# Natural x of the large rows by TensorE transposes, and another order of degree chunks and tail steps, in a two-layer graph network on 8 cores

## The chip, the cores and the metric

The kernel runs on the 8 cores of one Trainium2 chip. Every core works on its own 512 rows of the result and there is no exchange between cores. The metric is the device time of the slowest core, in microseconds. The changed kernel is timed against the kernel shown here.

## The reference, cut to what matters

```python
# x (4096, 256), adj (4096, 4096) of 0 and 1, symmetric, ones on the diagonal
def layer0(x):                       # graph convolution
    A = adj != 0
    return A @ (x @ W + b) / A.sum(0)[:, None]
def layer1(x):                       # attention inside graphs of 64 rows, over the first 2048 rows
    mask = same_graph
    a = where(mask, (x Wq' + bq) @ (x Wk' + bk)' / 16, 0)
    scores = (a + adj + adj) * where(mask, 1, -1e6)
    return (softmax(scores) * mask) @ (x Wv' + bv)
x = layernorm(x + layer0(x))
x = layernorm(x + layer1(x))
```

The program takes ptr as regular or goes to a general branch, which these inputs don't take. The attention is over the rows of x as they come out of the first layer norm, so every core needs those for the whole upper half (2048 rows, the "large" rows, which for a core are put in an order that begins with its own) and for its own 256 rows of the other half (the "small" rows).

## The kernel before, in words

**Layout.** Rows of x come in 8 groups of 512 (4 tiles of 128): groups 0 to 3 are the large rows, 4 to 7 the small ones. Group g is loaded turned (features on the partitions, `x_t`), because `x @ W` wants it so. The large rows are then loaded a second time in natural form (`x`), into the tile `xk`, since the residual `x + layer0` is made row by row. `xk` first holds the turned groups 0 to 3, so the natural load waits until the last turned group has been split (`xt_lo_ready`, L432).

**Hidden stage** (to about 39 us). For each group: ScalarE rounds turned x to a high part (`xT_hi`), VectorE makes the low part (`xT_lo`, L1170), TensorE multiplies in three passes (`hidden(g)`, 24 products, L609), VectorE adds the bias out of PSUM (`hsum`), ScalarE rounds that to `hid` high (L973), GpSimd subtracts for the low part (L501). Buffers are two deep. From the fifth group on VectorE also makes the first 0/1 tiles of the adjacency (`at`, L1178) between these steps.

**Stream of chunks.** The adjacency comes in 61 chunks, mostly of 1 MB, through five buffers `raw` (SyncE issues the load of chunk n when chunk n-5 has been used up, in the order of the list `STREAM`). There are four kinds. A *product* chunk (r, g) is compared with zero into one of three buffers `at`, and TensorE multiplies it with the hidden rows of group g into the sums of row group r (`layer0_products`, 32 products, L679); buffer `at` is free after the third product before. A *degree* chunk (r, g) only counts edges for the column sums. *Own* chunks give the products of the small rows, and *natural* chunks feed the softmax outside of the graph. ScalarE counts edges of all chunks with g up to 4 (L1005), four sums of 128x512 to a chunk (two where g is 4), strictly in the order of the list, and a degree chunk's buffer is free only once it has been counted. VectorE takes the chunks in the order of the list too. Chunks carry their place in the list here: chunk 22 is product (1, 7), chunk 26 was product (3, 3), chunk 30 is product (2, 0), chunk 32 is product (2, 2). Products of r = 1 stand at places 12 to 22, mixed with three degree chunks.

**Between.** After chunk 32 VectorE makes the residual and statistics of row group 0 (L1251 to L1267), then `at` of chunk 33, then normalises group 0 and makes the residual of group 1, then `at` of chunk 34 (product (2, 4), which TensorE takes behind the transposes of the normalised keys). For the residual it waits for the counts of the columns, for the sums that ScalarE took from PSUM (`take_sums`), and for the natural x.

**Tail** (from about 200 us). Own degree chunks D5, D6, D7 (places 52 to 54) are counted by VectorE (L1235). `softmax_large` makes the last scores, takes their row maximum (L1398) and multiplies it by -2 into the bias of the exponential (L1400). ScalarE makes the exponentials in eight pieces `exp_inside(c, e)` (L1042); TensorE turns the probabilities (L761), ScalarE rounds them to `pT_hi` (L1047), VectorE makes the low part `pT_lo` (`probs_lo(i)`, L1303), TensorE multiplies with the keys (`weighted_keys(i)`, L774). Between those VectorE makes the residual and norm of the small rows, and minima of the natural chunks. GpSimd makes the low parts of the keys (`kn`, L545) at that time.

## Time and profile before

| | us |
|---|---|
| three runs | 259.13, 258.67, 255.21 (median 258.67) |
| profiled execution | 258.65 |
| span of its slowest core (core 5) | 256.8 |
| spans of the eight cores | 251.7 to 256.8 |
| TensorE matmul busy | 229.2 |
| VectorE, ScalarE, GpSimd busy | 164.1, 147.7, 51.5 |
| loads and stores | 71.54 MB, 279 GB/s on average |

The span runs from the first to the last instruction of a core; the execution's time is 1.85 us longer. Rows are of core 5. A busy time says how long instructions of an engine ran, not that they set the end. For that the rows of waits (what an engine waited for) and the chain (each step followed back to what released it) are read.

### The profile page before, as it was taken

The numbers are of one execution on the slowest core, as the hardware profiler recorded it, in microseconds if no ns is written. First come the engines' busy times: TensorE is split into PE (matmuls) and PEld (weight loads), VectorE is DVE, ScalarE is ACT, GpSimd is POOL, SyncE is SP. The second block draws the span as 40 slices with busy tenths as digits, with TensorE's granted clock in tenths as the row PEclk, the third lists the DMA queues.
The fourth block names the chain that finished last, engine by engine and source line by source line (L and its number), as shares of the span: only waits on it lengthen the run. The fifth ranks groups of instructions, "written<-read, shape, count | busy, mean of one in ns | idle before, by whom it ended". The sixth has DMA issues, their size and how long they took to land.

```text
span 256.8 us, 4539 instructions; the slowest of 8 cores (251.7 to 256.8 us)
## 1 busy us (share of the span) xinstructions
PE 229.2 (89%) x1742; PEld 222.8 (87%) x1742; DVE 164.1 (64%) x296; ACT 147.7 (58%) x377; POOL 51.5 (20%) x56
## 2 busy tenths in 40 slices
PE   7999969999999999999959999997999976999900
PEld 7999959999999999999959999896999864999900
DVE  2378894527541184334337888756686949898994
ACT  2376527944799358069887438625460529595730
POOL 1049999000000000000000330001101492020011
PEclk9999999999989999999988999999799997797985
DMA  6999999999999996999999999999969999540002
GB/s 134 293 332 341 304 321 272 328 336 347 337 347 339 339 320 212 305 327 324 346 350 341 300 369 330 347 347 345 347 176 328 267 284 328 221 156 9 5 5 84
DMA packets 14342, 71.54 MB, mean 279 GB/s; under 512 B 1382, under 2 KB 4714, under 8 KB 7274
## 3 DMA queue, kind: packets, MB, share of 16 engines
q1 hardware_dynamic: 14314, 71.18, 83.9%
q8 instruction: 16, 0.26, 0.4%
q14 instruction: 12, 0.10, 0.1%
HBM read 70.65 MB, written 0.52 MB: 277 GB/s over the span
## 4 chain that ended last, share of the span: by engine, by line
PE 56%; DVE 19%; DMA 8%; ACT 7%; issue 4%; POOL 4%; SPq 1%; DVEq 0%; POOLq 0%; ACTq 0%
PE ps L679 30%; PE ps L609 10%; DMA raw<-in_adj_t 8%; PE ps L695 5%; ACT counted_edges L1005 5%; PE ps L774 4%; PE ps L616 3%; DVE xk L1261 2%; DVE xk L1281 2%; DVE xstats L1264 2%; DVE least L1244 2%; DVE at L1178 1%; POOL hid L501 1%; DVE xT_lo L1170 1%; DVE raw L1235 1%
## 5 line engine op out<-in xcount | busy, mean ns | idle before, releaser
L679 PE MATMUL ps<-hid,at 128*128 128x256 f32 x1024 | 127.7, 287 | 5.1 <-DVE at L1178 5.1
L679 PEld LDWEIGHTS ps<-hid,at 128*128 128x128 f32 x1024 | 126.4, 196 | 6.0 <-DVE at L1178 3.1
L1178 DVE TENSOR_SCALAR at<-raw 128x2048 fp32r<-128x2048 f32 x32 | 41.3, 1291 | 47.8 <-DMA raw<-in_adj_t 23.9
L1005 ACT ACTIVATE counted_edges<-at 128x512 uint8<-128x512 f32 x72 | 44.6, 624 | 21.6 <-DVE at L1178 20.6
L1005 ACT ACTIVATE counted_edges<-raw 128x512 uint8<-128x512 f32 x66 | 40.8, 620 | 21.8 <-DVE raw L1232 21.3
L538 POOL TENSOR_TENSOR rstd<-xmean,consts 128x4 f32<-128x4 f32 (+1 forms) x5 | 3.7, 733 | 151.0 <-DVE xmean L1267 151.0
L501 POOL TENSOR_TENSOR hid<-hsum,hid 128x512 fp32r<-128x512 f32 x16 | 28.4, 1805 | 14.7 <-ACT hid L973 14.7
L1232 DVE TENSOR_SCALAR raw<-raw 128x2048 f32<-128x2048 f32 (+1 forms) x17 | 20.2, 1191 | 7.6 <-DMA raw<-in_adj_t 7.5
L695 PE MATMUL ps<-hid,own_at 128*128 128x256 f32 x128 | 17.6, 301 | 0.0
L695 PEld LDWEIGHTS ps<-hid,own_at 128*128 128x128 f32 x128 | 17.1, 208 | 0.2
L609 PE MATMUL ps<-w_hi,xT_hi 128*128 128x256 f32 x64 | 13.5, 293 | 3.3 <-DVE xT_lo L1170 3.3
L774 PE MATMUL ps<-pT_hi,kn 128*128 128x256 f32 x64 | 15.6, 329 | 0.3 <-DVE pT_lo L1303 0.3
L973 ACT CAST hid<-hsum 128x512 fp32r<-128x512 f32 x16 | 9.5, 620 | 7.7 <-DVE hsum L1193 7.6
L1005 ACT ACTIVATION_READ_ACCUMULATOR counted_edges<-at 128x1 f32 x72 | 13.7, 190 | 0.0
L1244 DVE TENSOR_REDUCE least<-raw 128x1 f32<-128x2048 f32 x6 | 13.7, 2278 | 0.0
L609 PEld LDWEIGHTS ps<-w_hi,xT_hi 128*128 128x128 f32 x64 | 9.9, 191 | 4.2 <-DVE xT_lo L1170 3.9
L1037 ACT ACTIVATE raw<-raw,ebias 128x2048 f32<-128x2048 f32 x6 | 12.1, 2015 | 2.4 <-DVE ebias L1246 2.4
L774 PEld LDWEIGHTS ps<-pT_hi,kn 128*128 128x128 f32 x64 | 12.6, 229 | 0.7 <-DVE pT_lo L1303 0.7
L609 PE MATMUL ps<-w_lo,xT_hi 128*128 128x256 f32 x64 | 12.9, 283 | 0.0
L609 PE MATMUL ps<-w_hi,xT_lo 128*128 128x256 f32 x64 | 12.9, 282 | 0.0
L1005 ACT ACTIVATION_READ_ACCUMULATOR counted_edges<-raw 128x1 f32 x66 | 12.4, 188 | 0.0
L1193 DVE TENSOR_TENSOR hsum<-ps,b0b 128x512 f32<-128x512 f32 x16 | 10.4, 680 | 1.4 <-POOL hid L501 1.3
(190 smaller groups left out, 294.6 us busy)
## 6 DMA issues: line engine op xcount, KB each, us to landing
raw<-in_adj_t SPq DMA_DIRECT2D x49, 1024.0 KB, 12.9
raw<-in_adj_own SPq DMA_DIRECT2D x6, 1024.0 KB, 9.4
raw<-in_adj_t SPq DMA_DIRECT2D x6, 512.0 KB, 10.5
xk<-in_x_t SPq DMA_DIRECT2D x4, 512.0 KB, 6.2
xk<-in_x SPq DMA_DIRECT2D x4, 512.0 KB, 6.8
sc<-in_adj_own SPq DMA_DIRECT2D x4, 512.0 KB, 10.3
xt_spare<-in_x_t SPq DMA_DIRECT2D x3, 512.0 KB, 13.1
xt_last<-in_x_t SPq DMA_DIRECT2D x1, 512.0 KB, 17.1
```

The source lines that it names most:

```text
L501: nc.gpsimd.tensor_tensor(hid[:, t:t + 2, F:2 * F], hsum[:, g % 2, 2 * h:2 * h + 2, :], hid[:, t:t + 2, 0:F].bitcast(F32), ALU.subtract).t ...
L609: last = nc.tensor.matmul(out_, stationary(a, k), moving(b, k), start=(i == 0), stop=(i == len(passes) - 1))
L679: last = nc.tensor.matmul(ps[:, bank + t // 2, (t % 2) * F:(t % 2 + 1) * F], at[:, k % AT, q, t * P:(t + 1) * P], hid[:, GT * g + q, half ...
L695: last = nc.tensor.matmul(ps[:, OWN_BANK, u * F:(u + 1) * F], own_at[:, t + q, u * P:(u + 1) * P], hid[:, GT * group + q, half * F:(half + ...
L774: last = nc.tensor.matmul(ps[:, U_BANK, f * QW:(f + 1) * QW], a, b[:, i % PT, h * QW:(h + 1) * QW], start=(t == 0 and f == 0 and n == 0), ...
L973: nc.scalar.copy(hid[:, t:t + 2, 0:F], hsum[:, g % 2, 2 * h:2 * h + 2, :]).then_inc(hid_hi_ready, 1)
L1005: last = nc.scalar.activation(counted_edges[:, q, :], edges[:, q, :], ACT.Copy, accum_out=degp[:, GT * g + q, r:r + 1])
L1037: nc.scalar.activation(item, item, ACT.Exp, scale=2 * NEG, bias=ebias[:, j:j + 1], accum_out=zpart[:, j:j + 1]).then_inc(outside_done, 1)
L1178: ts(at[:, k % AT], raw[:, n % RAW], 0.0, None, ALU.not_equal).then_inc(at_ready, 1)
L1193: tt(hsum[:, g % 2, 2 * h:2 * h + 2, :], ps[:, bank, :].rearrange("p (t f) -> p t f", f=F), b0b[:, None, :].to_broadcast((P, 2, F)), ALU.a ...
L1232: ts(tiles, tiles, 0.0, None, ALU.not_equal).then_inc(degree_edges, 1)
L1244: nc.vector.tensor_reduce(least[:, j:j + 1], item, AX.X, ALU.min).then_inc(least_ready, 1)
```

## The change

Four edits.

- The four loads of natural x for the large rows go. TensorE makes natural x by transposing the turned x that is already there: `turn_x(g)`, 8 transposes of 128x128, behind `hidden(g + 1)`, into the four PSUM banks that the hidden stage leaves free. ScalarE copies them into `xk` over the turned x: `take_turned(g)`, two copies of 128x512, behind the rounding of turned group g + 4. Waits on `x_loaded` become waits on `x_turned`. SyncE no longer waits for `xt_lo_ready` before chunk 5.
- Degree chunks (5 to 7, 1) alternate with product chunks (3, 1) to (3, 3) instead of following them. Places 24 to 29 were product, product, product, degree, degree, degree; they are degree, product, degree, product, degree, product.
- In the tail `softmax_large` comes after the second own degree chunk instead of the first, `probs_lo(0)` ahead of the residual of the small rows, and `pT_hi` of the first turned probabilities ahead of the fourth exponential.
- The two biases (-2 times a maximum, 128x2) are made by ScalarE instead of VectorE.

```diff
-    STREAM += mixed(chunk("product", 1, range(GROUPS)), degrees_of(0)) + chunk("product", 3, LARGE)
-    STREAM += degrees_of(1) + chunk("product", 2, range(DG + 2)) + degrees_of(2)
+    STREAM += mixed(chunk("product", 1, range(GROUPS)), degrees_of(0)) + mixed(chunk("product", 3, LARGE), degrees_of(1))
+    STREAM += chunk("product", 2, range(DG + 2)) + degrees_of(2)
...
+        def turned_bank(g, pair):
+            return (1, 3)[pair] if g % 2 == 0 else (0, 2)[pair]
...
-                    if n == RAW:
-
-                        sp.wait_ge(xt_lo_ready, GROUPS)
-                        for group in LARGE:
-                            sp.dma_start(xk[:, GT * group:GT * (group + 1), :], x[group]).then_inc(x_loaded, 16)
...
+            def turn_x(g):
+
+                if g == 1:
+                    pe.wait_ge(vectors_ready, 1)
+                    pe.wait_ge(weights_products, 1)
+                if g >= 2:
+                    pe.wait_ge(x_turned, 2 * (g - 1))
+                for q in range(GT):
+                    for k in range(KT):
+                        last = nc.tensor.transpose(
+                            ps[:, turned_bank(g, q // 2), (q % 2) * F + k * P:(q % 2) * F + (k + 1) * P],
+                            xt_in(g)[:, k, q * P:(q + 1) * P], ident[:])
+                last.then_inc(x_turned_ps, 1)
...
             for g in range(1, GROUPS):
                 hidden(g)
+                if g <= DG:
+                    turn_x(g - 1)
...
                 if k == 0:
                     pe.wait_ge(vectors_ready, 1)
+                    pe.wait_ge(x_turned, 2 * DG)
...
+            def take_turned(g):
+
+                act.wait_ge(x_turned_ps, g + 1)
+                for pair in range(2):
+                    t = GT * g + 2 * pair
+                    nc.scalar.copy(xk[:, t:t + 2, :], ps[:, turned_bank(g, pair), :].rearrange("p (t f) -> p t f", f=F)
+                                   ).then_inc(x_turned, 1)
...
                 if g + 2 < GROUPS:
                     xt_hi(g + 2)
+                if 2 <= g < DG + 2:
+                    take_turned(g - 2)
...
                 def small_exps():
+                    act.wait_ge(smax_step, 1)
+                    nc.scalar.mul(bias[:, QT:2 * QT], mx[:, QT:2 * QT], -2.0).then_inc(bias_ready, 1)
...
+                act.wait_ge(max_step, 1)
+                nc.scalar.mul(bias[:, 0:QT], mx[:, 0:QT], -2.0).then_inc(bias_ready, 1)
                 act.wait_ge(bias_ready, 1)
-                for c in range(2):
-                    for e in range(QT):
-                        exp_inside(c, e)
+                exp_inside(0, 0)
+                exp_inside(0, 1)
+                exp_inside(1, 0)
                 for i in range(2 * DG):
...
                     hi(pT_hi[:, i % PT, :], ps[:, PT_BANK[i % PT], :], pT_ps, i + 1, pT_hi_ready)
+                    if i == 0:
+                        exp_inside(1, 1)
...
-                        dve.wait_ge(x_loaded, 16 * DG)
+                        dve.wait_ge(x_turned, 2 * DG)
...
-                    if item == ("degree", DG + 1, DG):
+                    if item == ("degree", DG + 2, DG):
                         softmax_large()
+                probs_lo(0)
                 dve.wait_ge(counted, len(COUNTED))
...
-                probs_lo(0)
                 probs_lo(1)
```

The order on ScalarE in the hidden stage, from the rounding of turned group 4 on. Before:

```order
L961 CAST xT_hi<-xt_spare 128x1024 [waits hid_done,xt_loaded4]
L973 CAST hid<-hsum 128x2x256 [waits hsum_ready] x2
L961 CAST xT_hi<-xt_spare 128x1024 [waits hid_done,xt_loaded5]
L973 CAST hid<-hsum 128x2x256 [waits hsum_ready] x2
L961 CAST xT_hi<-xt_spare 128x1024 [waits hid_done,xt_loaded6]
```

The same place now:

```order
L977 CAST xT_hi<-xt_spare 128x1024 [waits hid_done,xt_loaded4]
L996 COPY xk<-ps 128x512 [waits x_turned_ps]
L996 COPY xk<-ps 128x512
L989 CAST hid<-hsum 128x2x256 [waits hsum_ready] x2
L977 CAST xT_hi<-xt_spare 128x1024 [waits hid_done,xt_loaded5]
L996 COPY xk<-ps 128x512 [waits x_turned_ps]
L996 COPY xk<-ps 128x512
```

Two copies stand between the rounding of a turned group and the rounding of hidden rows, for four groups.

The order on VectorE from chunk 23 (product (3, 0)) to chunk 31 (`at<-raw` is a product chunk, `raw<-raw` a degree chunk). Before:

```order
L1178 TENSOR_SCALAR at<-raw 128x2048 [waits raw_loaded3,counted,at_used]
L1178 TENSOR_SCALAR at<-raw 128x2048 [waits raw_loaded4,counted,at_used]
L1178 TENSOR_SCALAR at<-raw 128x2048 [waits raw_loaded0,counted,at_used]
L1178 TENSOR_SCALAR at<-raw 128x2048 [waits raw_loaded1,counted,at_used]
L1232 TENSOR_SCALAR raw<-raw 128x2048 [waits raw_loaded2]
L1232 TENSOR_SCALAR raw<-raw 128x2048 [waits raw_loaded3]
L1232 TENSOR_SCALAR raw<-raw 128x2048 [waits raw_loaded4]
L1178 TENSOR_SCALAR at<-raw 128x2048 [waits raw_loaded0,counted,at_used]
```

Now:

```order
L1210 TENSOR_SCALAR at<-raw 128x2048 [waits raw_loaded3,counted,at_used]
L1264 TENSOR_SCALAR raw<-raw 128x2048 [waits raw_loaded4]
L1210 TENSOR_SCALAR at<-raw 128x2048 [waits raw_loaded0,counted,at_used]
L1264 TENSOR_SCALAR raw<-raw 128x2048 [waits raw_loaded1]
L1210 TENSOR_SCALAR at<-raw 128x2048 [waits raw_loaded2,counted,at_used]
L1264 TENSOR_SCALAR raw<-raw 128x2048 [waits raw_loaded3]
L1210 TENSOR_SCALAR at<-raw 128x2048 [waits raw_loaded4,counted,at_used]
L1210 TENSOR_SCALAR at<-raw 128x2048 [waits raw_loaded0,counted,at_used]
```

Product (3, 3) moves from the fourth to the seventh of these; product (2, 0) stays the eighth.

The order on VectorE in the tail, from own degree chunk D5. Before:

```order
L1235 TENSOR_SCALAR raw,degp<-raw 128x512 [waits raw_loaded2]
L1235 TENSOR_SCALAR raw,degp<-raw 128x512
L1309 ISA sc,mx4<-ps,sc 128x512 [waits s_ps]
...
L1398 TENSOR_REDUCE softmax<-mx4 128x2 [waits scores]
L1400 TENSOR_SCALAR softmax<-softmax 128x2 [waits max_step]
L1235 TENSOR_SCALAR raw,degp<-raw 128x512 [waits raw_loaded3]
...
L1235 TENSOR_SCALAR raw,degp<-raw 128x512 [waits raw_loaded4]
...
L1251 TENSOR_REDUCE deg<-degp 128x2 [waits own_counted,counted]
...
L1267 BN_AGGR xmean<-xstats 128x2 [waits stats_ready] x2
L1303 TENSOR_TENSOR pT_lo<-ps,pT_hi 128x512 [waits pT_hi_ready] x2
```

Now:

```order
L1267 TENSOR_SCALAR raw,degp<-raw 128x512 [waits raw_loaded2]
L1267 TENSOR_SCALAR raw,degp<-raw 128x512
L1267 TENSOR_SCALAR raw,degp<-raw 128x512 [waits raw_loaded3]
...
L1341 ISA sc,mx4<-ps,sc 128x512 [waits s_ps]
...
L1430 TENSOR_REDUCE softmax<-mx4 128x2 [waits scores]
L1267 TENSOR_SCALAR raw,degp<-raw 128x512 [waits raw_loaded4]
...
L1335 TENSOR_TENSOR pT_lo<-ps,pT_hi 128x512 [waits pT_hi_ready]
L1283 TENSOR_REDUCE deg<-degp 128x2 [waits own_counted,counted]
...
L1299 BN_AGGR xmean<-xstats 128x2 [waits stats_ready] x2
L1335 TENSOR_TENSOR pT_lo<-ps,pT_hi 128x512 [waits pT_hi_ready]
```

The multiplication behind the maximum is gone from VectorE, one own degree chunk stands ahead of the scores, and the first `pT_lo` ahead of the residual.

## Rows read from the trace of the kernel before

**Rows 1.** The page's first line.
```profile
span 256.8 us, 4539 instructions; the slowest of 8 cores (251.7 to 256.8 us)
```
**Rows 2.** DMA issues on the page: count, KB each, us to landing.
```profile
xk<-in_x SPq DMA_DIRECT2D x4, 512.0 KB, 6.8
```
**Rows 3.** Waits of TensorE: us in total, times, longest.
```profile
PE ps L679 <- DVE at L1178: 5.1, 4, 2.7
```
**Rows 4.** The chain, in order of time: start, us, what.
```profile
125.20 11.22 DMA raw<-in_adj_t
...
136.54 1.21 DVE at L1178
...
149.87 4.09 PE ps L679 x32
```
**Rows 5.** ScalarE in time: start, us, line, [idle before <-releaser]; chunk 17's count.
```profile
94.72 0.63 ACT L1005 ACTIVATE counted_edges<-raw 128x512 uint8<-128x512 f32 x1 [1.49 <-DVE raw L1232]
...
97.10 0.19 ACT L1005 ACTIVATION_READ_ACCUMULATOR counted_edges<-raw 128x1 f32 x1
```
**Rows 6.** VectorE in time: chunks 15, 22 and 32, and the first residual.
```profile
86.79 1.23 DVE L1178 TENSOR_SCALAR at<-raw 128x2048 fp32r<-128x2048 f32 x1 [8.13 <-PE ps L679]
...
104.31 1.23 DVE L1178 TENSOR_SCALAR at<-raw 128x2048 fp32r<-128x2048 f32 x1 [3.64 <-DMA raw<-in_adj_t]
...
136.54 1.23 DVE L1178 TENSOR_SCALAR at<-raw 128x2048 fp32r<-128x2048 f32 x1 [1.44 <-DMA raw<-in_adj_t]
137.79 0.22 DVE L1251 TENSOR_REDUCE deg<-degp 128x8 f32<-128x64 f32 x1
```
**Rows 7.** Stretches: length, busy by engine, granted clock, DMA share, GB/s.
```profile
96.00:100.00 4.00, 4.00 (x35) 4.00 (x35) 2.64 (x3) 3.85 (x13) 0.00 (x0) 1.00 0.48 154
...
104.00:136.00 32.00, 29.32 (x233) 29.14 (x232) 12.27 (x10) 22.35 (x69) 0.00 (x0) 0.95 0.99 334
...
132.00:136.00 4.00, 4.00 (x24) 4.00 (x23) 1.23 (x1) 2.99 (x11) 0.00 (x0) 0.59 0.99 363
```
**Rows 8.** Hidden stage in time, VectorE, then TensorE at the last group.
```profile
28.13 1.63 DVE L1170 TENSOR_TENSOR xT_lo<-xt_spare,xT_hi 128x1024 fp32r<-128x1024 f32 x1
29.68 2.31 DVE L1178 TENSOR_SCALAR at<-raw 128x2048 fp32r<-128x2048 f32 x1
...
35.51 0.51 PE L609 MATMUL ps<-w_hi,xT_hi 128*128 128x256 f32 x2 [2.55 <-DVE xT_lo L1170]
```
**Rows 9.** Nearest prices: transposes in time and by line, copies, a small multiplication.
```profile
148.58 1.03 PE L726 MATMUL ps<-ident,xk 128*128 128x128 f32 x8
...
L726 PE MATMUL ps<-ident,xk x32: 270/272/328, 148.6 to 202.4; 128*128 128x128 f32 x32
...
L1012 ACT COPY y<-ps 128x512 f32<-128x512 f32 x6 | 3.2, 600 | 4.5 <-PE ps L679 4.5
...
L1106 ACT ACTIVATE zweight<-zweight 128x4 f32<-128x4 f32 x1 | 0.2, 195 | 0.0
```
**Rows 10.** VectorE in time, in the tail.
```profile
210.07 0.16 DVE L1398 TENSOR_REDUCE softmax<-mx 128x2 f32<-128x8 f32 x1
210.27 2.09 DVE L1400 TENSOR_SCALAR softmax<-softmax 128x2 f32<-128x2 f32 x1
...
214.88 0.17 DVE L1251 TENSOR_REDUCE deg<-degp 128x2 f32<-128x16 f32 x1
...
216.95 1.26 DVE L1303 TENSOR_TENSOR pT_lo<-ps,pT_hi 128x512 fp32r<-128x512 f32 x2
```
**Rows 11.** GpSimd, ScalarE and TensorE in time, in the tail.
```profile
202.91 9.42 POOL L545 TENSOR_TENSOR kn<-xk,kn 128x1024 fp32r<-128x1024 f32 x4 [3.18 <-DVE own_at L1227]
...
212.39 0.72 ACT L1042 ACTIVATE sc<-sc,softmax 128x512 f32<-128x512 f32 x1 [4.70 <-DVE softmax L1400]
...
215.23 1.04 ACT L1047 CAST pT_hi<-ps 128x512 fp32r<-128x512 f32 x2
...
213.97 3.38 PE L761 MATMUL ps<-ident,sc 128*128 128x128 f32 x16 [3.43 <-ACT sc L1042]
```

More of the change, by code:

```diff
@@ L241, in gnn_then_graph_attention @@
         xt_loaded = [sem(f"xt_loaded{g}") for g in range(GROUPS)]
-        x_loaded = sem("x_loaded")
+        x_turned_ps = sem("x_turned_ps")
+        x_turned = sem("x_turned")
         vectors_loaded = sem("vectors_loaded")
@@ L1398, in softmax_large @@
                     nc.vector.reduce_max(mx[:, large], mx4[:], AX.X).then_inc(max_step, 1)
-                    dve.wait_ge(max_step, 1)
-                    ts(bias[:, large], mx[:, large], -2.0, None, ALU.mult).then_inc(bias_ready, 1)
                 def degrees_counted(g):
@@ L1487, in _ @@
                 dve.wait_ge(smax_step, 1)
-                ts(bias[:, small], mx[:, small], -2.0, None, ALU.mult).then_inc(bias_ready, 1)
                 outside_natural(3)
```

## The prediction

> **What bounds the kernel now.** I read the page first, then TensorE's waits, the chain in order of time, the timelines of the engines around each link of that chain, and busy time by stretch. The span is 256.8 us [rows 1]; the execution's own time, 258.65, is 1.85 more and equals the median of the runs (258.67), so I make the sum against 258.65.
>
> The kernel passes from bound to bound. In the hidden stage VectorE is late at the end: TensorE waits 2.55 us for the last `xT_lo`, behind a VectorE that has been busy since 28 us [rows 8]. After that TensorE sets the pace: in the whole rest it waits for `at` only four times, 5.1 us together, the longest 2.7 [rows 3], and all four come after 128 us. Until about 95 us VectorE waits for TensorE, 8.13 us ahead of chunk 15 [rows 6], because the three `at` buffers are full. With them the five load buffers fill, and the loads wait too.
>
> Around 97 us the bound changes. Chunk 22 takes the buffer of degree chunk 17, which is free when ScalarE has counted it: that count begins when VectorE has prepared the chunk, behind an `at` that waited for TensorE, and ends at 97.10 + 0.19 = 97.29 [rows 5]. Meanwhile the queue runs dry: the DMA share is 0.48 from 96 to 100 [rows 7]. From there loads set the pace: VectorE finds chunk 22 at 104.31 and chunk 32 at 136.54, both times released by the DMA [rows 6], with the DMA at 0.99 and 334 GB/s between [rows 7]. That is 32.23 us for ten chunks, 3.22 each. With chunk 32 VectorE begins the residual (137.79 [rows 6]), and its work up to `at` of chunk 34 releases TensorE at 149.87 [rows 4]. That work doesn't depend on loads.
>
> From there to the tail the chain runs through VectorE, ScalarE and TensorE in turns, in code that is unchanged. In the tail the bias, a multiplication of 128x2, takes 2.09 us on VectorE, from 210.27 to 212.36 [rows 10], while GpSimd works without a break from 202.91 to 212.33 [rows 11]; ScalarE's exponentials (212.39) and TensorE (213.97, after 3.43 us of waiting) stand behind it [rows 11].
>
> **The change, part by part.**
>
> *Transposes.* 32 on TensorE, in four sets of 8. A set of the same size took 1.03 us from its first start to its last end [rows 9], so 4.1 us. The last set stands ahead of the sixth group, so all four lie before the wait of 2.55 us, which can take them up: 4.1 - 2.55 = 1.5 us later for the first product. Below, nothing: if VectorE, which from 28.13 works `xT_lo`, `at`, `xT_lo` [rows 8], gets to these no later than now, and GpSimd's share falls out better. Above, 4.1, if VectorE moves along with TensorE. I take +1.5, as the row it rests on is the wait itself.
>
> *A rule weighed.* Eight transposes went by in 1.03 us, though each of them lasts 272 ns [rows 9]: they overlap. The Trainium skill, in "TensorE: Matmul & The Clock Gate", Part 4 (PE-mode transpose), puts a transpose at about 275 ns in a kernel and adds that transposes don't count as busy for the clock. The trace agrees in the duration of one. By that page's figure as a price the four sets would be 8.8 us and not 4.1, and the sum near 262 (an estimate). I go by the set.
>
> *Copies.* Eight on ScalarE, 600 ns each by the row of the same shape out of PSUM [rows 9], 4.8 us in all, in pairs of 1.2 us ahead of rounding hidden rows. Behind them wait GpSimd's subtractions. Cost nothing as long as GpSimd has a subtraction in hand, which it mostly has there; if not, they are part of the 4.1 above.
>
> *Loads.* Four of 512 KB go, 2.1 MB, or 6.3 us at 334 GB/s [rows 2, 7]. Also gone is SyncE's wait for the last `xT_lo`, with all loads of the stream queued behind it. I count nothing for this. What hides it: the loads get ahead by some 6 us at 40 us, but then stop at full buffers sooner, since buffers are freed by TensorE's pace until 97 us. The dry stretch of rows 7 gets longer and the issue of chunk 22, which hangs on a count behind TensorE, comes no earlier: 97.29 + 1.5 = 98.8. From issue to VectorE it took 104.31 - 97.29 = 7.0; at least it takes its own transfer, 3.22. Before, an older chunk was still moving (0.48 of 4 us, 1.9 us of transfer [rows 7]); now it is in. I take 5.5, close to the row. Chunk 32 comes at 98.8 + 5.5 + 32.2 = 136.5, as now. **Term: 0**, with bounds of -3.8 (nothing at the transposes, 3.22) and +4.1 (all of them, 7.0).
>
> *Order of chunks.* Four products and three degree chunks stand ahead of chunk 30 in both orders, so chunk 32 has the same place. Product (3, 3) comes three chunks later (9.7 us), at about 126.9 instead of 117.2 by this pace. TensorE then waits for it and less for chunk 30. A wait like the old 2.7 cost more than itself: the granted clock was 0.59 of full in the 4 us behind [rows 7], which is 0.41 x 4 = 1.6 us; the new wait may or may not bring that. It costs nothing as long as VectorE releases chunk 34's product at 149.87; if TensorE arrives later, up to about 1 us. On ScalarE the counts alternate as well. That frees buffers later (degree chunk 24 must be counted before chunk 29 is loaded), but leaves two loads in flight, so 0.
>
> *Tail.* The bias on ScalarE costs 0.2 us [rows 9] instead of 2.09, so exponentials start at about 210.5 instead of 212.39, 1.9 earlier. The first `pT_hi` follows three exponentials (0.72 each) and the first 4 of 16 transposes (3.38 / 4 = 0.85) [rows 11]: TensorE from 213.97 - 1.9 = 212.1 to 212.9, ScalarE to 213.5. `pT_lo(0)` takes half of 1.26 [rows 10]: it ends at 214.1. Behind it now stands the residual of the small rows, 216.95 - 214.88 = 2.07, and `pT_lo(1)`: 216.9, where before it was 216.95 + 1.26 = 218.21. So VectorE is 1.3 ahead there, even though it waits for `pT_hi(0)` some 2 us (free after the last own degree chunk at about 211.5). VectorE has little idle time from there to the end, so this is what reaches it. TensorE is further ahead (its first weighted product could start up to 3.4 sooner), and removes another short wait of VectorE. **Term: -1.5**; bounds 0 and -3.4. The second bias, and the degree chunk moved into VectorE's idle time before the scores, cost nothing.
>
> Sum: 0 - 1.5, so 258.65 - 1.5 = 257.15, **257.2 us**.
>
> **Rivals.**
>
> A, the forecast: 257.2; chance 0.53. Its own range, with a microsecond either way at chunk 32 and 0.5 to 3 in the tail, is 255.2 to 259.
>
> B, loads pay after all: chunk 32 comes several us earlier and TensorE goes through without its wait. It gains 2.7 [rows 3] and 1.6 of clock, less 1.5 of transposes: 2.8, with the tail 4.3, so 254.4. For it: the DMA at 0.99 for 32 us. Against it: chunk 22 can't be issued before its buffer is counted. Chance 0.15.
>
> C, slower: the hidden stage takes on all the transposes. VectorE's steps follow TensorE's groups, and pairs of copies hold up GpSimd, on which VectorE's buffers wait. Then the first product starts 4.1 later, and chunk 22's count with it, 2.6 at chunk 32 after the 1.5 that the dry queue gives back; with the tail 259.8. It decides once the first product starts over 3 us later. For it: VectorE is already the one waited for [rows 8]. Against: TensorE's waits there. Chance 0.15.
>
> D, transposes don't overlap beside products: 32 x 0.272 = 8.7, less 2.55 is 6.2 at the first product, 4.7 at chunk 32, 261.9 in all. The set of 8 in 1.03 us speaks against it, so 0.04. The page of the Trainium skill named above would have it so, and would add a lower clock in the hidden stage.
>
> E, the tail doesn't do what it says: VectorE waits for `pT_hi(0)` about as long as it had worked on the bias, TensorE's or ScalarE's later steps end last, and 258.7 remains. Chance 0.13.
>
> **Range and chances.** A 2% difference, 5.2 us, is about what a measurement of this kernel can tell from no change. 253.6 to 260.3 takes in A, E, most of B and the core of C. Faster by over 2% (under 253.5): a third of B, and 0.08 of A with the tail's and chunk 32's far bounds together, 0.13. Slower by over 2% (over 263.8): half of D and the far end of C (7.0 instead of 5.5, and a wait at product (3, 3) with its clock), 0.04. Within: 0.83.
>
> **What would show it.** In the profile after: the first layer product at 39 to 41 us, with TensorE's wait for the last `xT_lo` under 1 us; transposes in sets of about 1 us with the clock at full; a dry DMA queue before 98 us, longer than now; chunk 32 at VectorE near 136.5, and TensorE released for chunk 34 near 150; a bias of 0.2 us on ScalarE right behind the maximum, the first `pT_lo` done some 4 us after the maximum begins (now 7.5, from 210.07 to 217.58), and from the maximum to the end 1.5 us less. The prediction is wrong if chunk 32 comes more than 2 us earlier or later, or if the tail keeps its length.

## The result, and the profile after

The changed kernel took 261.01 us (median of four runs, 260.75 to 261.58), the kernel before 258.17 over its four runs (258.67 in the three that the prediction had). The ratio is 1.0135, 95% interval 1.0099 to 1.017: slower, by less than 2% but outside the range given. In some executions the cores of one or both dies run at a lower clock whatever the kernel; such executions, or such cores, are left out of every comparison here.

The first row is the page's first line (before: [rows 1]), then the spans and granted clocks of all cores.

```profile
span 259.3 us, 4608 instructions; the slowest of 8 cores (251.4 to 259.3 us)
```
```profile
core 0: 256.7 us, clock 0.949
core 1: 257.0 us, clock 0.940
core 2: 258.2 us, clock 0.951
core 3: 253.5 us, clock 0.957
core 4: 259.3 us, clock 0.945
core 5: 251.4 us, clock 0.972
core 6: 252.4 us, clock 0.965
core 7: 259.0 us, clock 0.944
```

The fastest core (251.4) is as fast as the fastest before (251.7). The slowest sets the time, and the cores now stand 8 us apart instead of 5. The table follows the path of the prediction, from the traces of all eight cores in one execution of each kernel and for the slowest core of each (5 before, 4 after).

| us | mean of 8, before | after | slowest, before | after |
|---|---|---|---|---|
| first product starts | 38.3 | 39.7 | 38.5 | 40.8 |
| product (1,0) starts | 81.6 | 84.0 | 82.8 | 85.1 |
| chunk 22 issued | 96.2 | 98.5 | 97.3 | 99.6 |
| chunk 22 landed | 102.9 | 104.8 | 104.2 | 107.1 |
| chunk 32 landed | 135.0 | 136.7 | 136.4 | 138.5 |
| first residual | 136.3 | 138.2 | 137.8 | 139.8 |
| maximum of the scores | 208.5 | 211.3 | 210.1 | 214.4 |
| from there to the end | 45.6 | 44.7 | 46.8 | 44.8 |

**Hidden stage.** Transposes by line (count; duration in ns min/median/max; first and last start), then the copies, after the change. The second fence is TensorE in time at the last group and at the first product, the third a stretch of the hidden stage (length; busy us of TensorE, its weight loads, VectorE, ScalarE, GpSimd with counts; granted clock, DMA share, GB/s).

```profile
L651 PE MATMUL ps<-ident,xk x32: 270/272/274, 19.1 to 31.1; 128*128 128x128 f32 x32
...
L996 ACT COPY xk<-ps x8: 579/584/590, 24.0 to 35.8; 128x512 f32<-128x512 f32 x8
```
```profile
26.59 1.03 PE L651 MATMUL ps<-ident,xk 128*128 128x128 f32 x8
...
37.83 0.50 PE L608 MATMUL ps<-w_hi,xT_hi 128*128 128x256 f32 x2 [0.72 <-DVE xT_lo L1202]
...
40.80 0.88 PE L695 MATMUL ps<-hid,at 128*128 128x256 f32 x6
```
```profile
20.00:40.00 20.00, 19.28 (x164) 19.08 (x163) 16.21 (x16) 13.67 (x23) 14.50 (x10) 1.00 0.91 313
```

A set of eight takes 1.03 us, as priced, and the clock stays at its full level through it. TensorE's wait for the last `xT_lo` shrank from 2.55 us [rows 8] to 0.72. By the rule weighed in the prediction (the Trainium skill, "TensorE: Matmul & The Clock Gate", Part 4) one transpose is about 275 ns, and the trace agrees with 272. As a price of a set it would be 2.2 us, an estimate, where the trace has 1.03, since eight of them overlap; that its sum, near 262, lies close to the measured time is chance.

**The weights' stage.** Between products (0,7) and (1,0) TensorE makes the products of the weights, the last twenty of them with one column each, and then the own products of the first half. Here is the stretch on core 4 after the change, columns as above.

```profile
76.00:78.00 2.00, 2.00 (x15) 2.00 (x16) 0.88 (x1) 1.98 (x6) 0.00 (x0) 0.78 0.96 299
78.00:80.00 2.00, 2.00 (x11) 2.00 (x11) 0.00 (x0) 2.00 (x8) 0.00 (x0) 0.50 1.02 324
80.00:82.00 2.00, 2.00 (x17) 2.00 (x16) 0.00 (x0) 1.91 (x7) 0.00 (x0) 0.87 1.03 291
```

The granted clock falls to 0.50, the lower of its two levels (1.2 GHz), soon after the one-column products (73.7 to 76.0 on this core), and comes back by itself. The own products take 9.39 us on such a core and 7.91 on one without the fall. Before, three cores of eight had it, core 5 among them (the row below is of that core, before); after, all eight.

```profile
76.00:78.00 2.00, 2.00 (x11) 2.00 (x11) 0.56 (x1) 2.00 (x7) 0.00 (x0) 0.50 1.04 365
```

**The dry queue.** VectorE in time at chunks 22 and 32, then the DMA in the dry stretch and behind it (before: [rows 6, 7]).

```profile
107.23 1.23 DVE L1210 TENSOR_SCALAR at<-raw 128x2048 fp32r<-128x2048 f32 x1 [4.24 <-DMA raw<-in_adj_t]
...
138.61 1.23 DVE L1210 TENSOR_SCALAR at<-raw 128x2048 fp32r<-128x2048 f32 x1 [1.71 <-DMA raw<-in_adj_t]
139.79 0.22 DVE L1283 TENSOR_REDUCE deg<-degp 128x8 f32<-128x64 f32 x1
```
```profile
99.00:103.00 4.00, 4.00 (x36) 4.00 (x35) 2.64 (x3) 3.17 (x10) 0.00 (x0) 1.00 0.24 68
107.00:138.00 31.00, 27.35 (x213) 26.94 (x212) 12.27 (x10) 22.35 (x69) 0.00 (x0) 0.94 1.00 332
```

The queue is drier than before (0.24 of four microseconds against 0.48), and behind it the DMA is as full and as fast as it was. On this core, chunk 22 came to VectorE 7.6 us after its issue, not 5.5. TensorE's waits for `at` hardly changed (before: [rows 3]):

```profile
PE ps L695 <- DVE at L1210: 5.8, 4, 2.5
```

**Tail.** VectorE in time around the maximum, then ScalarE (before: [rows 10, 11]).

```profile
211.88 0.69 DVE L1267 TENSOR_SCALAR_CACHE_REDUCE raw<-raw 128x512 f32<-128x512 f32 x1 [1.65 <-DMA raw<-in_adj_t]
...
214.44 0.16 DVE L1430 TENSOR_REDUCE softmax<-mx 128x2 f32<-128x8 f32 x1
...
217.75 0.69 DVE L1335 TENSOR_TENSOR pT_lo<-ps,pT_hi 128x512 fp32r<-128x512 f32 x1 [1.51 <-ACT pT_hi L1073]
...
222.39 0.69 DVE L1335 TENSOR_TENSOR pT_lo<-ps,pT_hi 128x512 fp32r<-128x512 f32 x1
```
```profile
214.63 0.20 ACT L1112 ACTIVATE softmax<-softmax 128x2 f32<-128x2 f32 x1 [4.23 <-DVE softmax L1430]
214.87 0.72 ACT L1068 ACTIVATE sc<-sc,softmax 128x512 f32<-128x512 f32 x1
```

The bias takes 0.20 us and the exponentials start 0.43 after the maximum. But on this core VectorE waits 1.65 us for the load of own degree chunk 53, behind which the scores now stand (before: 52), and VectorE waits 1.51 us for the first `pT_hi`.

### The profile page after: what moved, and what is told of

It reads as the page before. It is cut to its first block, busy times and chain, and to the rows that moved or that the text cites. A ratio compares the mean times of both kernels' runs of the same rounds, so it can differ in the third digit from the quotient of the medians.

```text
span 259.3 us, 4608 instructions; the slowest of 8 cores (251.4 to 259.3 us)
## 1 busy us (share of the span) xinstructions
PE 231.2 (89%) x1774; PEld 225.6 (87%) x1774; DVE 160.0 (62%) x294; ACT 151.5 (58%) x387; POOL 47.7 (18%) x56
## 4 chain that ended last, share of the span: by engine, by line
PE 59%; DMA 16%; DVE 14%; ACT 5%; issue 3%; POOL 1%; SPq 0%; DVEq 0%; POOLq 0%; ACTq 0%
PE ps L695 38%; PE ps L608 11%; DMA raw<-in_adj_t 9%; DMA raw<-in_adj_own 5%; PE ps L711 4%; ACT counted_edges L1031 3%; DVE least L1276 3%; PE ps L790 2%; DMA xk<-in_x_t 2%; DVE xT_lo L1202 1%; PE ps L651 1%; DVE pT_lo L1335 1%; DVE xk L1313 1%; DVE at L1210 1%; DVE raw L1264 1%
## 5 line engine op out<-in xcount | busy, mean ns | idle before, releaser
L1210 DVE TENSOR_SCALAR at<-raw 128x2048 fp32r<-128x2048 f32 x32 | 40.2, 1257 | 51.1 <-DMA raw<-in_adj_t 23.2
L1031 ACT ACTIVATE counted_edges<-raw 128x512 uint8<-128x512 f32 x66 | 40.8, 622 | 18.2 <-DVE raw L1264 17.5
L500 POOL TENSOR_TENSOR hid<-hsum,hid 128x512 fp32r<-128x512 f32 x16 | 24.5, 1553 | 20.9 <-ACT hid L989 20.9
L790 PE MATMUL ps<-pT_hi,kn 128*128 128x256 f32 x64 | 14.4, 311 | 0.0
L608 PE MATMUL ps<-w_lo,xT_hi 128*128 128x256 f32 x64 | 13.6, 295 | 0.0
L608 PE MATMUL ps<-w_hi,xT_lo 128*128 128x256 f32 x64 | 13.5, 294 | 0.0
L790 PEld LDWEIGHTS ps<-pT_hi,kn 128*128 128x128 f32 x64 | 11.6, 212 | 0.0
```

What stands on the lines that cost most here:

```text
L500: nc.gpsimd.tensor_tensor(hid[:, t:t + 2, F:2 * F], hsum[:, g % 2, 2 * h:2 * h + 2, :], hid[:, t:t + 2, 0:F].bitcast(F32), ALU.subtract).t ...
L608: last = nc.tensor.matmul(out_, stationary(a, k), moving(b, k), start=(i == 0), stop=(i == len(passes) - 1))
L790: last = nc.tensor.matmul(ps[:, U_BANK, f * QW:(f + 1) * QW], a, b[:, i % PT, h * QW:(h + 1) * QW], start=(t == 0 and f == 0 and n == 0), ...
L1031: last = nc.scalar.activation(counted_edges[:, q, :], edges[:, q, :], ACT.Copy, accum_out=degp[:, GT * g + q, r:r + 1])
L1210: ts(at[:, k % AT], raw[:, n % RAW], 0.0, None, ALU.not_equal).then_inc(at_ready, 1)
```

## The experiments

Times are medians, and ratios are to the kernel before on the same chip. Since one execution gives eight spans, the last columns add the mean span over cores (standard errors: 0.1 to 0.5 us, more for e5 to e8) with its difference to the kernel before on the same chip, and how far the slowest core stands above the mean of its execution: the time goes by the slowest.

| run | ratio [95%] | mean span, against before | slowest over mean (before) |
|---|---|---|---|
| the change | 1.0135 [1.0099, 1.017] | 255.7 | 3.5 |
| e1 x alone | 1.0129 [1.0078, 1.0179] | 255.4, +2.3 | 3.8 (2.4) |
| e2 all but x | 0.9985 [0.9952, 1.0018] | 252.6, -0.4 | 2.4 |
| e3 scores first | 1.0102 [1.0045, 1.0159] | 254.9, +1.8 | 3.3 |
| e4 tail alone | 0.9995 [0.9955, 1.0035] | 252.6, -0.5 | 2.7 |
| e5 no loads | too few runs | 253.4, +0.4 | 3.1 (3.4) |
| e6 turned late | one run | 255.7, +2.7 | 2.5 |
| e7 own later | one run | 253.1, +0.1 | 4.0 |
| e8 both | one run | 257.2, +4.2 | 2.5 |
| e9 transposes alone | 1.0042 [1.0006, 1.0077] | 254.7, +1.4 | 2.3 (2.3) |
| e10 late, VectorE | 1.0067 [1.0024, 1.011] | 254.9, +1.6 | 2.3 |
| e11 columns split | 1.0074 [1.0039, 1.0109] | 254.3, +1.0 | 3.3 |
| e13 idle loads | 1.0112 [1.002, 1.0204] | 256.6, +1.9 | 3.0 (2.4) |
| e12 split and tail | 0.9969 [0.9925, 1.0012] | 254.6, -0.2 | 1.5 |

**Which part of the change.** Four runs take it apart: the edit on x alone (e1), all the rest (e2), the change with the scores back at their old place (e3), and the tail's edits alone (e4). In e1, against the kernel before:

```diff
-                        sp.wait_ge(xt_lo_ready, GROUPS)
-                        for group in LARGE:
-                            sp.dma_start(xk[:, GT * group:GT * (group + 1), :], x[group]).then_inc(x_loaded, 16)
...
                 hidden(g)
+                if g <= DG:
+                    turn_x(g - 1)
```

> The kernel before with the transposes in place of the natural loads, and nothing else changed. Theory T (the hidden stage grows and the loads it saves were worth nothing): the first layer product starts about 1.4 us later (39.7 on the mean of the cores, 38.3 before), chunk 22 is issued some 2 us later, VectorE starts the first residual 1.5 to 2 us later, the tail is as before; time +1.5 to +2.5 us against before. Rival R1 (loads pay, the loss comes from the other edits): the first residual no later than before, time -3 to 0.

> The changed kernel with the natural loads put back and the transposes taken out: order of chunks, order of the tail and biases on ScalarE remain. Theory T: up to the first residual as before (within 0.5 us); from the maximum to the end 1 us shorter than before; but the scores of the large rows stand behind own degree chunk 53, so that on cores where this chunk comes late the maximum is up to 2 us later; time -1 to +1 us against before. Rival R2 (the new order of chunks costs, as it holds up counts and buffers): the first residual over 1 us later, time +1 to +3.

e1: 260.8 us against 257.2, the whole loss, and more than theory T expected (2.5 at most): T has the mean span right (+2.3) and not the slowest core (+3.6). e2: 256.9, level. The loss is the edit on x; R1 and R2 fall.

In e3 against the change, and the tail's edits of e4:

```diff
-                    if item == ("degree", DG + 2, DG):
+                    if item == ("degree", DG + 1, DG):
                         softmax_large()
```
```diff
+                act.wait_ge(max_step, 1)
+                nc.scalar.mul(bias[:, 0:QT], mx[:, 0:QT], -2.0).then_inc(bias_ready, 1)
...
+                probs_lo(0)
                 dve.wait_ge(counted, len(COUNTED))
```

> The changed kernel with the scores of the large rows back behind own degree chunk 52 instead of 53. Theory T: the maximum no longer waits for chunk 53; time between its use and the start of the third at() of product (3, 4) comes back to 44 to 45.5 us on all cores from up to 47.2, and the whole is 1 to 2 us faster than the changed kernel, still some 1 us slower than before. Rival R3 (late loads in the tail come from elsewhere and the maximum waits for TensorE's scores anyway): no difference from the changed kernel, +2.5 to +3.5 against before.

> The kernel before with the tail's edits alone and without the moved scores: biases on ScalarE, the first low part of the probabilities ahead of the residual of the small rows, the first high part ahead of the fourth exponential. Theory T: all as before up to the maximum, and 1 to 2 us less from there to the end (45.6 on the mean of the cores before): time -1 to -2 us. Rival R4 (the tail ends on other steps, so the bias saves nothing): from the maximum to the end within 0.4 us of before, time 0.

e3 took 259.88 us, about 1 less than the change, with intervals that overlap: likely, not shown. e4 shortens the way from the maximum to the end by 1.1 us in the mean of the cores (45.6 to 44.5), and the mean span by 0.5. In the time of the slowest core nothing is left that can be measured, where theory T expected 1 to 2 us.

**What the loads are worth, and whether the place matters.** e5 leaves out the loads (the first lines of e1's diff) and puts nothing in their stead. e6 has the transposes ahead of products (1,5) to (3,0), behind the place from which chunk 22's issue hangs. e7 moves the own products of the first half behind products (3,2) to (2,1) and keeps the loads; e8 is e6 with that move.

```diff
+        TURNED_AT = [(1, 5), (1, 6), (1, 7), (3, 0)]
...
+                    if (r, g) in TURNED_AT:
+                        turn_x(TURNED_AT.index((r, g)))
                     layer0_products(k, SUMS_BANK[r], g)
```
```diff
+        OWN_AT = [(3, 2), (3, 3), (2, 0), (2, 1)]
...
-                        for group in LARGE:
-                            own_first(group)
+                    if (r, g) in OWN_AT:
+                        own_first(OWN_AT.index((r, g)))
```

> The kernel before without the four loads of natural x and without SyncE's wait ahead of them, and without the transposes: the residual of the large rows is made from turned x, so this part of the result is left out. It is half of the edit on x, the half that was costed at nothing. Theory T (the whole loss is TensorE's added work in a stretch where TensorE sets the pace; the loads are worth only what the dry queue gives back): first product at 38.3 and chunk 22 issued at 96.2 as in the kernel before (means over cores), chunk 22's issue to landing 6.0 instead of 6.8, chunk 32 some 0.6 us earlier, 257 to 258.2 us. Own products at the full clock (7.9 us) on most cores, as before. Rival B (loads pay, the transposes ate it): chunk 32 3 us earlier, 254.5 to 255.5. Rival K (the clock falls among the own products because loads are gone and other engines have got ahead, not because of transposes): own products 9.4 us on six or more cores, chunk 22 issued about a microsecond later.

> The kernel before with x made by transposes instead of loaded, but the four sets stand ahead of products (1,5), (1,6), (1,7) and (3,0), behind the place from which chunk 22's issue hangs, with banks 5 and 6; ScalarE copies them behind its counts there. Theory T: the loss came from the place. First product at 38.3, own products at the full clock on most cores, chunk 22 issued at 96.2, chunk 32 as in the run without loads; TensorE is 3.5 us later at chunk 26, but it waits there for chunk 30 (2.7 us), so 257 to 259. Rival P (transposes and copies cost their time wherever they stand, since TensorE has hardly a gap): 260 to 262, as the change.

> The kernel before, loads of x and all, with one thing moved: the four sets of own products of the first half (7.9 to 9.4 us of TensorE between products (0,7) and (1,0)) now stand behind products (3,2), (3,3), (2,0) and (2,1). Theory T (TensorE's pace sets chunk 22's issue, from then on loads set the pace): product (1,0) starts at about 72.5 instead of 81.6, chunk 22 is issued up to 8 us earlier, the queue doesn't run dry, and chunk 32 lands 3 to 4 us earlier (what the queue lost in its dry stretch); of this 2 to 3.5 us are left at the end: 254.5 to 256.5. Rival Q (TensorE is the bound up to chunk 32 as well, the work is only moved): 257.5 to 260.

> Both moves together: x by late transposes, own products of the first half behind products (3,2) to (2,1). Theory T: the loads saved (2.1 MB, 6.3 us at 334 GB/s) were worth nothing only because TensorE set the pace before chunk 22; with that gone the queue delivers chunk 32 up to 6 us earlier than in the run with own products moved alone, less what TensorE's transposes (3.5 us) take back: 250 to 255. Rival B2 (loads saved never pay, because buffers are freed too late even then): the same as own products moved alone, within 1 us, or slower by the transposes.

e5: first product at 38.0, chunk 22 issued at 95.4, no core with the fall of the clock, so rival K falls. Chunk 22 lands 5.85 us after its issue (6.7 with the loads), chunk 32 1.3 us earlier, of which 0.8 was there at the issue already; the mean span is not shorter. Rival B falls: the loads are hidden. e5's two times, 257.09 and 259.68, are too few for a ratio. But the mean hides something. These are cores 0 and 1 of e5 from 97 to 101 us, a few microseconds after chunk 22's issue (94.7 and 95.6); columns as above.

```profile
97.00:101.00 4.00, 4.00 (x35) 4.00 (x35) 2.28 (x2) 2.88 (x10) 0.00 (x0) 1.00 1.01 418
```
```profile
97.00:101.00 4.00, 4.00 (x36) 4.00 (x35) 1.95 (x2) 3.23 (x11) 0.00 (x0) 1.00 0.75 238
```

Core 0 moves 418 GB/s and core 1 238; in the stretch from chunk 22 to 32 each moves some 330. (Core 1 is still dry in the first of the four microseconds. Each row counts from the start of its own core; that both start together is taken, not shown.) Cores 0 and 1, 2 and 3, 4 and 5, 6 and 7 behave like this as pairs: in e5, e1, e3, e10 and the change, all without the loads, the core of a pair that issued chunk 22 first had it after 4.7 to 6.0 us (means 4.8 to 5.3), the other after 6.5 to 7.7 (6.9 to 7.25). In e6 and in e11 below, also without them, four pairs of eight do so; the other four issued within 0.4 us of each other, and neither core had it before 5.4 us. With the loads (before) it is 6.5 and 7.0. The Trainium skill ("HBM Reference", Specifications (TRN2)) says that the two cores of a pair share the bandwidth of one memory, about 716 GB/s, and that one alone gets about 425. The two rows fit that, 418 for one and 656 together. That the sharing makes the order is argued from these rows: no run has only one core of a pair loading.

e6 took 260.20 us. Chunk 22 is issued at 96.3, and chunk 32 lands at 134.7, as before, and still the first residual is 1.9 us late. VectorE in time says why:

```profile
136.06 1.23 DVE L1203 TENSOR_SCALAR at<-raw 128x2048 fp32r<-128x2048 f32 x1 [2.30 <-ACT counted_edges L1024]
138.79 0.22 DVE L1276 TENSOR_REDUCE deg<-degp 128x8 f32<-128x64 f32 x1 [1.50 <-ACT counted_edges L1024]
```

It now waits for ScalarE's counts, which the copies have pushed back, no longer for loads. Rival P gives the time. e7 (cores 4 to 7) took 258.63 us: with the own products out of the way product (1,0) starts at 73 and chunk 22 is issued at 90.7, 5.5 earlier, but chunk 32 lands only 1.4 earlier, and the mean span stays. Rival Q gives the time, but not the reason: the queue doesn't run dry any more, and the DMA is the bound. On core 4 it is at 1.00, with 335 GB/s, from 102 to 133 us (columns as above):

```profile
102.00:133.00 31.00, 29.33 (x241) 29.02 (x240) 12.27 (x10) 23.46 (x74) 0.00 (x0) 0.99 1.00 335
```

In e8 chunk 32 lands 3.6 to 5.4 us earlier than before (129.6 to 131.4 on cores 0, 1, 6 and 7), so saved loads do pay on the DMA once TensorE is out of the way. The first residual is only 1.2 us earlier; on core 7:

```profile
130.20 1.23 DVE L1204 TENSOR_SCALAR at<-raw 128x2048 fp32r<-128x2048 f32 x1 [2.39 <-DMA raw<-in_adj_t]
134.84 0.22 DVE L1277 TENSOR_REDUCE deg<-degp 128x8 f32<-128x64 f32 x1 [3.41 <-ACT counted_edges L1025]
```

And e8 took 261.62 us, where theory T expected 250 to 255: from the first residual to the maximum these cores need 77 us instead of 72, and why is open. So there is little to gain up to chunk 32. DMA and TensorE have hardly a gap (0.99, and 29.32 of 32 us [rows 7]), and already in the kernel before the change ScalarE's last count that the first residual needs (chunk 31) ends at 137.52 + 0.19 = 137.71, 0.08 us ahead of it (core 5):

```profile
137.52 0.19 ACT L1005 ACTIVATION_READ_ACCUMULATOR counted_edges<-at 128x1 f32 x1
```

Time taken from one is claimed by the next, and work added to one shows.

**The price of the transposes, and of the clock.** e9 keeps the loads and adds only the transposes, whose results nobody reads. e10 is e6 with VectorE for the copies. e11 is e1 with the one-column products spread between the own products.

```diff
-                nc.scalar.copy(xk[:, t:t + 2, :], ps[:, 5 + pair, :].rearrange("p (t f) -> p t f", f=F)
+                nc.vector.tensor_copy(xk[:, t:t + 2, :], ps[:, 5 + pair, :].rearrange("p (t f) -> p t f", f=F)
```
```diff
                         for group in LARGE:
                             own_first(group)
+                            if group < 3:
+                                column_products(group)
```

> The kernel before, with its loads of natural x, plus the four sets of eight transposes at the place where the change has them; nobody copies or reads what they write. It splits the loss at the first product and the falls of the clock between TensorE's transposes and ScalarE's copies. Theory T (it is TensorE's work): first product at 39.5 to 39.9 (38.3 before, 39.7 in the change, means over cores), own products at 9.4 us, with the clock at half for a stretch, on six or more cores, chunk 22 issued at about 98.3, 259.5 to 261.5 us. Rival G (it is the copies, with GpSimd's subtractions and VectorE behind them): first product at 38.3 to 38.7, own products at 7.9 us on most cores, 257 to 258.5 us.

> As the run with late transposes (ahead of products (1,5) to (3,0)), but VectorE takes the eight copies, behind its work on chunks (1,7), (3,0), (3,1) and (3,3), instead of ScalarE, whose counts ended last before the first residual there (1.50 us). Theory S (the late transposes cost by ScalarE's counts; TensorE's own gap of 2.7 us takes in most of its 3.5 us): first residual at 136 to 137 (138.2 with ScalarE's copies, 136.3 in the kernel before), mean span over cores 253 to 254.5, 257 to 259 us. Rival P (TensorE has no room anywhere): residual at 138 or later, mean span 255.5 or more, 259.5 to 261.

> The edit on x alone (transposes in the hidden stage, no loads of natural x), plus one move: the twenty one-column products of the weights, 2.2 us together ahead of the own products, are spread behind the first three sets of own products. Theory K (the clock falls to half among the own products behind these one-column products; it does so more often with the transposes ahead): own products at the full clock on most cores (from their first start to the last end about 10.1 us with the one-column products inside, instead of 9.4 plus 2.2), product (0,0) to product (1,0) 42.8 us on six or more cores instead of on two, about 1 us earlier at chunk 22, 259.5 to 260.5 us. Rival N (the fall has another cause, for example all cores working at once): 44.3 us on most cores as with the edit alone, 260.5 to 261.5.

e9: first product at 39.8, the fall of the clock on six cores, chunk 22 issued at 98.3: all of TensorE's share as theory T has it, and rival G's mechanism falls. But the median time is 258.5 us against 257.6 before, about 1 us more, under what T expected (259.5), within G's range, and far from the 3.3 of e1. The trace is of an execution of 260.32 us, the slowest of eleven, so its steps may stand later than is usual for e9. e10: first residual at 137.1 (138.2 with ScalarE's copies), so the counts were about half of e6's loss there, and TensorE's own time is the rest. Neither S nor P alone.

e11 shows what keeps the clock up. No core falls any more among the own products; the rows are those of core 2, its slowest.

```profile
76.00:78.00 2.00, 2.00 (x19) 2.00 (x19) 1.21 (x1) 0.00 (x0) 0.00 (x0) 1.00 1.14 299
78.00:80.00 2.00, 2.00 (x20) 2.00 (x19) 0.00 (x0) 0.00 (x0) 0.00 (x0) 1.00 0.93 303
80.00:82.00 2.00, 2.00 (x19) 2.00 (x19) 0.00 (x0) 0.09 (x1) 0.00 (x0) 1.00 0.98 311
```

Products (0,0) to (1,0) take 42.76 us on all eight cores (44.3 with the fall), and the mean span is 1.0 us above the kernel before on its chip, where e1 is 2.3 above. Rival N falls. The same instructions in another order keep the clock up. Counted over the traces with the one-column products in one piece and own products behind them: 32 of 40 cores fell where transposes stand in the hidden stage (the change, e1, e3, e9, e13), 11 of 48 where they don't (before, e2, e4, e5, e6, e10). The transposes are not needed for it: in e8, without them in the hidden stage and with products (1,0) behind the one-column ones, the clock fell on cores 0, 1, 6 and 7 alike (in e7 on one of six). Why transposes that end 45 us earlier make it more frequent is open.

**Loads put back.** e1's slowest core stands 3.8 us above the mean, e9's 2.3. e13 gives e1 four idle loads of the same size.

```diff
+                    if n == RAW + 2:
+                        sp.wait_ge(hid_done, RT)
+                        for group in LARGE:
+                            sp.dma_start(sc[:, group // 2, (group % 2) * GT * F:(group % 2 + 1) * GT * F],
+                                         x[group].rearrange("p t f -> p (t f)")).then_inc(idle_loaded, 16)
```

> The edit on x alone (transposes in the hidden stage, no loads of natural x), with four loads of the same 512 KB put back: they bring natural x to a place where nobody reads it, two chunks later than the old loads stood. So the kernel does strictly more than the edit alone. In the runs so far the edit alone made the cores 2.3 us slower in the mean, but the slowest core, which sets the time, 3.6; the cores 0 and 1, 2 and 3, 4 and 5, 6 and 7 stood 4.5 us apart (2.3 before), and in each such pair the core that issued chunk 22 first had it after about 5.0 us, the other after about 7. Theory M (the two cores of a pair share what feeds their loads; with the loads gone both run dry before chunk 22, the first to issue takes all of it, the other pays, so that the slowest core gets none of the gain): with the idle loads the pairs stand 2 to 3 us apart again, the slowest core is 2.3 to 2.8 us above the mean instead of 3.6, the mean stays at 254.7 to 255.5, and the time falls to 258.5 to 260. Rival C2 (the loss beyond TensorE's share comes from ScalarE's copies, the loads don't matter): pairs stay 4 us apart, 260.5 to 261.5.

The pairs stand 3.1 us apart (4.5 in e1, 2.1 before), so the loads even them out in part; chunk 22 still comes after 5.9 us on the first core of a pair and 7.3 on the other. The time is 261.18, against 258.85 before on this chip. The ranges of M and C2 were worked out on e1's chip, where the kernel before took 257.2; the ratio 1.0112 makes 260.1 there, between M's range and C2's, and its interval [1.002, 1.0204] takes in both. So e13 doesn't decide. Nor do missing loads alone make the cores uneven: in e10, without loads and with the same order at chunk 22, pairs end 2.1 us apart and the slowest core stands 2.3 above the mean. How the rest beyond TensorE's share divides between ScalarE's copies and the uneven pairs stays open. The mean span of e13 is 0.5 us more above the kernel before than that of e9 (1.9 and 1.4), which could be the copies with their waits, but the errors (0.4 and 0.2) allow zero as well. The unevenness of e1 over e9 is 1.5 us at the slowest core.

**What did some good, together.** e12 is the kernel before with the tail's edits and the one-column products moved between the own products, no transposes of x.

> The parts that did some good, on the kernel before with its loads: the tail's edits (bias on ScalarE, first probabilities earlier) and the one-column products of the weights moved behind the first and second set of own products, so that the clock doesn't fall there. No transposes of x. By the runs so far the tail is worth 0.4 us in the mean span of the cores and the clock 0.3 (a fifth of the cores fell by 1.5 us): 256.3 to 257.5 us, at best 0.3% under the kernel before, and 1.5% under the change. Rival: the weights come 4 us later, ScalarE's count of chunk 17 with them, and it is level with the kernel before or slightly slower.

It took 257.70 us against 258.85, 0.9969 [0.9925, 1.0012]: 1.6% under the change by their ratios, and perhaps 0.3% under the kernel before, which the interval leaves open. No core's clock fell among the own products, and the way from the maximum to the end is 44.5, but chunk 22 landed 8.3 us after its issue in the profiled execution.

## Why the prediction was wrong, by its own steps

*Transposes, +1.5 at the first product.* Measured +1.4 in the mean of the cores (from +0.9 in e1 to +1.6 in e13). The set's 1.03 us and the cover by the 2.55 us wait were right. On the slowest core it was 2.3, 0.8 more than the term. Rivals C and D fall by their own signs (the first product under 3 us later, sets of 1.03 us); that their times, 259.8 and 261.9, lie nearer to the measured 261.0 than the forecast's is chance.

*Copies, 0.* 584 ns each, near the 600 of the price. Whether they cost anything is not shown: 0.5 us in the mean span between e9 and e13, within the errors.

*What the prediction did not have: the clock.* It looked for a falling clock at the new wait ahead of product (3,3). There it falls as it did before behind the wait ahead of chunk 30 (0.61 from 132 to 136 us; before, 0.59 [rows 7]). What is new lies in the weights' stage: 1.5 us on five more cores of eight, 0.9 in the mean. The trace of before has this fall, on its slowest core too, so between the slowest cores it makes no difference; but it could have been read there as a cost that more cores might come to pay.

*Loads, term 0.* **This is the step that failed.** It said that the dry queue gives back what TensorE loses, because an older chunk would no longer be moving and chunk 22 would come 5.5 us after its issue instead of 7.0. Two of its reasons were right (loads hidden: e5; chunk 22's issue hangs on TensorE: 96.2 to 98.5 with product (1,0)), and so was the place where chunk 22 finds an empty queue. But the gain goes to one core of each pair: 5.3 us for the first, 7.2 for the second (in the change), 6.3 in the mean against 6.7 before. The kernel's time is that of the slowest core, which is such a second one. On core 4 it was 7.6 to VectorE, although the queue had been dry, and chunk 32 came at 138.61, not 136.5, beyond the two microseconds that the prediction set as its test. Between the slowest cores the first residual is 2.0 us later, where the term was 0.

*Order of chunks, 0.* Right in the time (e2 against e4). TensorE's new wait is there, 2.5 us at the longest. Chunk 34's product, expected near 150, starts at 152.96 on core 4, 1.1 us after VectorE has its `at` ready (151.82): TensorE comes last there. e1 has the same with the old order (1.3 us on its slowest core), so it is not the order's price.

*Tail, -1.5.* The steps came as told: bias 0.20 us, first `pT_lo` done 4.0 us after the maximum's start (218.44 - 214.44). The gain from the maximum to the end was mis-sized: 0.9 in the mean, 1.1 in e4. And that "the degree chunk moved into VectorE's idle time before the scores" costs nothing was wrong on late cores: there VectorE waits for the load of chunk 53, and the maximum came 1 us later in the mean, counted from the first residual (72.2 to 73.1). About 0.6 of that is the moved chunk: with the scores back at their old place (e3) it is 72.5. So the tail's sum is about 0, as rival E had it, though mostly by another way. **This is a second term that failed**: between the slowest cores the way from the first residual to the end is 0.4 us longer (119.0 to 119.5), not 1.5 shorter. The two terms miss by about two microseconds each and together make the difference to the forecast. Late cores lose in this stretch without the moved chunk as well: on e1's slowest core the maximum comes 74.5 us after the first residual, and VectorE waits 2.31 us for an `own_at` load there.

Added up for the mean of the cores: 1.4 + 0.9 - 0.5 = 1.8 at the first residual (1.8 measured), + 1.0 - 0.9, so 1.9. The rest of the loss is the spread: the slowest core went up by 2.4 in these two executions, and by 3.5 by the ratio.

## What to carry to other kernels

Where one engine is busy without a gap and the loads behind it are hidden, replacing loads by that engine's work lost here, though the loads were 2.1 MB: read which resource has a gap in the stretch where the work lands, not which one carries more in the total. A gain that depends on an empty queue must be counted for the slowest core; here only one core of a pair got it. A bunch of small products can be followed by a lower clock under the large ones behind it; here spreading them between the large ones kept it up.

## What had not been expected of the hardware

- Cores 0 and 1, 2 and 3, 4 and 5, 6 and 7 seem to compete for loads: 418 GB/s and 238 in the same four microseconds after their starts, 4.8 and 6.9 us for chunk 22, issued 0.5 to 1 us apart (e5). In e1 pairs end 4.5 us apart, before 2.3; in e10, also without the loads of x, 2.1.
- TensorE's clock often falls to half for about 3 us behind twenty one-column products (43 of the 88 cores counted above), though TensorE counts as busy all the time; the same products in three pieces among products of 256 columns leave it at full (e11, eight cores of eight).
